# The inverse root of a layer norm taken by GpSimd in two parts of four chunks, with the shift made for one part alone

### What is the reference?

```python
def _layernorm(x, g, b):
    mu = jnp.mean(x, axis=-1, keepdims=True)
    var = jnp.mean(jnp.square(x - mu), axis=-1, keepdims=True)
    return (x - mu) * jax.lax.rsqrt(var + LN_EPS) * g + b

for i in range(4):
    xs = _layernorm(x.reshape(b * t, p, d), ln_s_g[i], ln_s_b[i])
    x_s = _attention(xs, w_qkv_s[i], w_out_s[i], b_out_s[i]).reshape(b, t, p, d)
    xt = (x + x_s).transpose(0, 2, 1, 3).reshape(b * p, t, d)
    xt = _layernorm(xt, ln_t_g[i], ln_t_b[i])
    x_t = _attention(xt, w_qkv_t[i], w_out_t[i], b_out_t[i])
    x_t = x_t.reshape(b, p, t, d).transpose(0, 2, 1, 3)
    x = _layernorm(x_s + x_t, ln_f_g[i], ln_f_b[i]) + x
# then: x = conv input + x; t = x + moe(layernorm(x))
```

### Which lines change?

GpSimd takes the power of columns 4 to 7 (the chunks that ScalarE normalises) in one instruction and that of columns 0 to 3 in a second one, and signals after each, so `rstd_ready` counts two for each layer norm. VectorE waits for the first alone, makes the shift for columns 4 to 7 alone, then waits for the second and normalises its chunks 0 to 3. All other readers of rstd wait for both. ScalarE, as before, waits for the shift.

```diff
                 if q.step == "stats":
                     pool.wait_ge(var_ready, q.nth + 1)
-                    nc.gpsimd.tensor_tensor(rstd[:, q.nth % 4, :], veps[:, q.nth % 4, :], mhalf[:, :],
-                                            ALU.pow).then_inc(rstd_ready, 1)
+                    for cols in (slice(HC // 2, HC), slice(0, HC // 2)):
+                        nc.gpsimd.tensor_tensor(rstd[:, q.nth % 4, cols], veps[:, q.nth % 4, cols], mhalf[:, cols],
+                                                ALU.pow).then_inc(rstd_ready, 1)
...
-                    dve.wait_ge(rstd_ready, stat.nth + 1)
                     if q.kind != C:
+
+                        dve.wait_ge(rstd_ready, 2 * stat.nth + 1)
+                        late = slice(HC // 2, HC)
                         nc.vector.scalar_tensor_tensor(
-                            out=shift[:, shift_row(q.kind, q.half), :], in0=mv[:, of, :, 0], scalar=-1.0,
-                            in1=rstd[:, slot, :], op0=ALU.mult, op1=ALU.mult).then_inc(shift_ready, 1)
+                            out=shift[:, shift_row(q.kind, q.half), late], in0=mv[:, of, late, 0], scalar=-1.0,
+                            in1=rstd[:, slot, late], op0=ALU.mult, op1=ALU.mult).then_inc(shift_ready, 1)
+                    dve.wait_ge(rstd_ready, 2 * stat.nth + 2)
                     for c in range(HC if q.kind == C else HC // 2):
                         last = nc.vector.tensor_scalar(dst[:, c, 0:P], src[:, c, :], mv[:, of, c, 0:1],
                                                        rstd[:, slot, c:c + 1], ALU.subtract, ALU.mult)
...
                     dve.wait_ge(fin_step, finals)
-                    dve.wait_ge(rstd_ready, stat.nth + 1)
+                    dve.wait_ge(rstd_ready, 2 * stat.nth + 2)
...
                     stat = STEPS["stats", q.layer, E, q.half, 0]
-                    dve.wait_ge(rstd_ready, stat.nth + 1)
+                    dve.wait_ge(rstd_ready, 2 * stat.nth + 2)
```

### What does the profiler show before the change?

One profiled execution on the slowest core, in us unless ns is written; L12 is line 12 of the kernel. 1 busy time (PEld: TensorE's weight loads), 2 busy tenths in 40 slices (PEclk: granted clock), 3 DMA queues, 4 the chain that ended last, 5 costly groups with the idle time before them and its releaser, 6 DMA issues.

```text
span 634.3 us, 19975 instructions
## 1 busy us (share of the span) xinstructions
PE 515.0 (81%) x8256; PEld 443.5 (70%) x8256; DVE 448.8 (71%) x1302; ACT 324.2 (51%) x539; POOL 252.9 (40%) x199
## 2 busy tenths in 40 slices
PE   6778898888898887978898788797877736999991
PEld 5577777677777766776677677576756636999991
DVE  3767848979884888797858978883889566434444
ACT  2535854395377437736754485367453404333430
POOL 5423701461271142524603361282152471777751
PEclk9969979899996998999989899996995757999997
DMA  5000007300000100000001000000004013124314
GB/s 150 3 1 2 3 2 248 118 3 19 2 3 3 35 2 2 3 19 2 3 3 35 3 2 19 2 4 1 2 3 134 32 50 91 53 76 129 118 35 149
DMA packets 17847, 24.74 MB, mean 39 GB/s; under 512 B 2880, under 2 KB 12480, under 8 KB 17696
## 3 DMA queue, kind: packets, MB, share of 16 engines
q1 hardware_dynamic: 15264, 18.30, 9.5%
q0 software_dynamic: 2496, 5.18, 2.4%
HBM read 17.25 MB, written 9.33 MB: 42 GB/s over the span
## 4 chain that ended last, share of the span: by engine, by line
PE 42%; DVE 32%; ACT 10%; POOL 6%; issue 6%; DMA 2%; SPq 0%; DVEq 0%; ACTq 0%; POOLq 0%
PE turn L727 8%; PE score L1016 7%; PE small L1028 6%; DVE stats L1050 6%; PE small L911 3%; DVE rope L1171 3%; ACT k L658 3%; POOL rstd L530 3%; PE score L803 3%; DVE top L1200 3%; PE small L963 3%; DVE prob L1202 3%; POOL dispatched L577 2%; PE score L861 2%; DVE x_nrm L1104 2%
## 5 line engine op out<-in xcount | busy, mean ns | idle before, releaser
L530 POOL TENSOR_TENSOR rstd<-veps,mhalf 128x8 f32<-128x8 f32 x28 | 46.3, 1653 | 229.0 <-DVE veps L1093 225.1
L727 PE MATMUL turn<-ident,prob 128*128 128x128 f32 x384 | 61.9, 312 | 15.9 <-ACT prob L665 8.2
L1200 DVE TENSOR_REDUCE top<-score 128x16 f32<-128x1024 f32 (+1 forms) x48 | 58.5, 1218 | 20.2 <-PE score L861 19.9
L727 PEld LDWEIGHTS turn<-ident,prob 128*128 128x128 f32 x384 | 49.3, 160 | 24.6 <-issue 9.3
L675 ACT ACTIVATE probT<-turn 128x512 f32<-128x512 f32 x64 | 35.9, 598 | 50.9 <-PE turn L727 50.8
L1202 DVE TENSOR_TENSOR prob<-score,top 128x1024 f32<-128x1024 f32 x48 | 58.8, 1224 | 1.6
L665 ACT ACTIVATE prob<-prob 128x1024 f32<-128x1024 f32 x48 | 50.1, 1056 | 13.0 <-DVE prob L1202 12.8
L1016 PE MATMUL score<-xT,w_now 128*128 128x128 f32 x368 | 50.5, 283 | 4.0 <-issue 3.0
L586 POOL DMA_INDIRECT answers<-y_sb,home x46 | 44.5, 968 | 21.1 <-DVE y_sb L1337 12.5
L713 ACT ACTIVATE hT<-score 128x512 f32<-128x512 f32 x46 | 27.5, 597 | 48.5 <-PE score L1016 48.4
L1016 PEld LDWEIGHTS score<-xT,w_now 128*128 128x128 f32 x368 | 46.3, 198 | 4.8 <-issue 4.4
(11 more groups left out here) (140 smaller groups left out, 1179.2 us busy)
## 6 DMA issues: line engine op xcount, KB each, us to landing
w_all<-in_w SPq DMA_DIRECT2D x2, 2048.0 KB, 14.2
dispatched<-in_slots_init SPq DMA_DIRECT2D x2, 1518.0 KB, 10.1
slots<-dispatched SPq DMA_DIRECT2D x6, 396.0 KB, 4.8
pairs<-answers SPq DMA_DIRECT2D x8, 256.0 KB, 3.9
ws<-in_w_s SPq DMA_DIRECT2D x4, 257.0 KB, 2.8
wt<-in_w_t SPq DMA_DIRECT2D x4, 257.0 KB, 2.6
vec<-in_vec_in SPq DMA_DIRECT2D x4, 256.0 KB, 3.8
out_x<-x_in SPq DMA_DIRECT2D x8, 128.0 KB, 1.9
```

Source lines behind the costliest of these rows:

```text
L530: nc.gpsimd.tensor_tensor(rstd[:, q.nth % 4, :], veps[:, q.nth % 4, :], mhalf[:, :], ALU.pow).then_inc(rstd_ready, 1)
L727: last = nc.tensor.transpose(turn[:, u % 2, j * P:(j + 1) * P], src, ident[:, :])
L1200: nc.vector.tensor_reduce(tops, mine, AX_X, ALU.max).then_inc(top_ready, 1)
```

### What were the times without the change?

| What | Value |
|---|---|
| Time, median of 3 runs | 638.36 us (634.07 to 640.95) |
| The profiled execution | 636.09 us, its span 634.3 us |
| TensorE busy | 515.0 us, 81% |
| VectorE busy | 448.8 us, 71% |
| ScalarE busy | 324.2 us, 51% |
| GpSimd busy | 252.9 us, 40% |
| Chain that ended last | PE 42%, DVE 32%, ACT 10%, POOL 6% (rstd L530 3%) |
| GpSimd's powers (L530) | 28 of 1,653 ns, 46.3 us |
| GpSimd's additions x_bias (L561), 128 x 1,024 | 16 of 2,356 ns |

### Faster or slower?

New time over old: 1.0074, so slower.

The kernel after takes 640.83 us (median of 20 runs, 636.91 to 645.50), the kernel before beside it 637.63 us (median of 20). The ratio is 1.0074 with a 95% interval of 1.0052 to 1.0095, so the change costs about 4.7 us (3.3 to 6.1). The ratio is not the plain quotient of the two medians, which lie 3.2 us apart; the two means lie 3.9 us apart (640.96 and 637.07 us).

The account below looks back on a forecast made before the run. It took VectorE's leading chunks, which need both powers, as the bound: 0.23 us fixed cost less 0.08 us shift, 12 x 0.15 = 1.8 us at most, about 1.2 us staying: 639.5 us, range 635 to 646 us.

Parts of the forecast that it names:

- no change beyond 1%: Whole kernel: time stays within 1%, chance 0.81; faster by over 1% 0.06, slower by over 1% 0.13.
- ScalarE's early start is worth nothing: Layer norms: ScalarE starts up to 0.8 us earlier, but VectorE's four chunks lead and still need both parts.
- The size of the fixed cost: Second GpSimd power: 0.18 us from additions plus 0.05 us between instructions, 0.23 us; with the shift's 0.08 us gained, net 0.15 us.
- the 12 waits on the root: 12 of 28 places where VectorE waits for the root lose 0.15 us each; at the others nothing changes.
- The sum: Whole kernel: 12 x 0.15 = 1.8 us at most; part falls into other waits, about 1.2 us stay.
- The way to a much slower kernel: If the power's 1.65 us is mostly fixed, 12 times 1.57 us gives +19 us, 657 us; slower by over 1% 0.13.

### Why the prediction's time came out inside its range, and which steps of it missed

**The outcome.** The kernel became slower by 0.74% (0.52 to 0.95%), about 4.7 us, inside the forecast of no change beyond 1%; the forecast time was 639.5 us, the measured median 640.83 us. The time is near because the whole effect is small beside 638 us. The effect itself was forecast at 1.2 us against 3.2 us (medians) to 4.7 us (ratio) measured, and the forecast was counted from a median of three runs that lay 0.7 us above the later one of twenty (638.36 and 637.63 us): that part is luck. The main cause is the fixed cost of the second power: two powers of four columns take 2.00 us where one of eight took 1.65 us, and VectorE's first chunk waits for both. With the power split and the shift of all eight columns made behind both parts, so that nothing starts early, the kernel still lost 0.92% (0.58 to 1.26%), and with the power whole and only the narrower shift kept the ratio was 0.9999 (0.9962 to 1.0036).

**That ScalarE's early start is worth nothing: right.** ScalarE's chunks start 0.64 us earlier after the power's start, and its copy of the transposed (turned) chunks still waits for TensorE's turn of VectorE's chunks; the idle time ahead of the copy grew from 0.15 to 1.06 us. With the shift made behind both powers, ScalarE's chunks started 0.98 us later again and the copy moved by 0.08 us, just what the shift takes between the power and VectorE's chunks. The forecast had the early start at up to 0.8 us, half of the power; it is 0.64 us, as the first part carries the fixed cost too. The stretch that was read for this is the second norm of that half in the third layer (of x_mid, ahead of the temporal attention), not its first; the reading holds for it as it stands.

**The size of the fixed cost: missed.** The forecast took 0.18 us from GpSimd's additions and 0.05 us for a gap between two instructions, 0.23 us together. There is no such gap: two powers of 1,007 ns take 2.00 us together. And the power has a larger fixed cost: medians of 1,646, 1,007 and 691 ns for eight, four and two columns give 0.16 us per column and 0.37 us fixed. Two powers take 0.35 us more than one (2.00 and 1.65 us); less the shift's 0.08 us, VectorE's chunks come 0.27 us later and not 0.15 us. The Trainium skill, GPSIMD Engine Reference, section 3.1, names what stands around each GpSimd instruction: a dispatch, which is a broadcast to its eight cores and a look-up by the software of each, and a join on the slowest of the eight. A fixed part in each instruction here agrees in kind; but what all instructions share can be no more than the addition's 0.18 us of the power's 0.37 us, and no run here says what the rest is.

**That only the 12 waits on the root count, and nothing changes elsewhere: missed.** The forecast said that at the other 16 powers VectorE comes later than both parts. In the norm behind the attention the power runs beside VectorE's 2.18 us of subtractions. Before, it ended 0.33 us ahead of them, and VectorE went on 2.30 us after the variance (veps) was started; with two powers it goes on after 2.43 us in half 0 of three layers, and 0.40 us later than before in the last layer. One more power stands between two sends of GpSimd, which moved by 0.36 us. The list of waits on the root in the kernel before shows none of these, since cover that is only just enough shows as no wait. With this norm's powers in four parts and all others whole the kernel lost 1.42% (0.84 to 1.99%), so these powers are on the path once their 0.33 us of cover is used up.

**The sum.** On the chain that ended last there are eight norms ahead of the attentions at 0.27 us, the input's norm at 0.34 us, the norms behind the attention at 0.8 us together and the send at 0.36 us: 3.7 us, inside the measured 3.3 to 6.1 us. The nine norms at the head of this list are nine of the 12 waits that were forecast; the other three are not on that chain. The forecast had 1.8 us at most and let a third of it fall into other waits. Nothing shows such a discount: with half of the roots left out, 0.63 us less at ten places of the chain came out as 6.2 us less (4.1 to 8.3). The 1 us between 3.7 and 4.7 us is not resolved, and it may be noise: the medians lie 3.2 us apart and the means 3.9 us. The mean granted clock is 0.9121 over the runs after and 0.9125 over those before, so the clock doesn't explain it; whether GpSimd's other work, later by 0.36 us behind each power, adds something was not tried.

**The way to a much slower kernel.** It needed a power that is mostly fixed, and the power is fixed for 0.37 us of 1.65. With four powers of two columns, where the fixed part is paid four times, the loss was 2.65% (2.02 to 3.27%).

### What carries over to other kernels?

Splitting an instruction so that one consumer starts early pays only if that consumer's part leads; if the other part leads, it pays the fixed cost of the second instruction. Take the fixed part from that same operation at two widths, as other operations of the engine can have half of it. Where work of another engine covers a wait, compare the two lengths before calling it free: the list of waits shows nothing until the cover is gone.

### What did the runs show of the hardware?

GpSimd's power costs 0.16 us for each column of 128 values and 0.37 us fixed, where its addition costs 2.1 ns for each column and 0.18 us fixed (0.452 us for 128 columns, 2.356 us for 1,024): with so few columns the width matters far more than I had thought, and leaving four of eight out made the power 0.63 us shorter (1.65 and 1.02 us).

The same power of two columns takes longer beside VectorE's subtractions of the norm behind the attention, each of which reads two tensors of SBUF. The tile's row for four powers beside them (only that norm's powers in four parts), and for four ahead of an attention (all powers in four parts), where VectorE adds a tensor of SBUF to one of PSUM and then waits (min/median/max ns):

```profile
L533 POOL TENSOR_TENSOR rstd<-veps,mhalf x4: 692/768/814, 236.2 to 238.5; 128x2 f32<-128x2 f32 x4
```

```profile
L532 POOL TENSOR_TENSOR rstd<-veps,mhalf x4: 689/692/699, 346.6 to 348.6; 128x2 f32<-128x2 f32 x4
```

Four in a row take 2.97 us there and 2.66 us here. VectorE hardly pays: its subtractions take 346 to 348 ns each beside the power (kernel before, second layer's half 0) and 343 to 345 ns where no GpSimd power or addition runs (last layer's half 1). Beside an addition of GpSimd over 1,024 columns it is another matter. In the last layer's half 0 of the kernel before, seven of the eight subtractions take 339 to 341 ns and one takes 2,458 ns; it ends at 476.37 us, just behind the addition (476.21 us):

```profile
473.64 4.30 DVE L1104 SCALAR_TENSOR_TENSOR x_nrm<-x_sum,mv,vec 128x128 f32<-128x128 f32 x8
473.78 2.43 POOL L567 TENSOR_TENSOR x_bias<-x_bias,x_in 128x1024 f32<-128x1024 f32 x1
```

The Trainium skill, SBUF — State Buffer, "SBUF: two separate sides", says that a VectorE instruction with two SBUF inputs and a GpSimd instruction that reads SBUF lock one pair of ports for the whole instruction, and the loser waits for the other to end. Beside the addition the trace agrees in full. Beside the power it does not: the slowest power took 0.12 us more, less than the 0.34 us that one subtraction of VectorE takes, and no subtraction waited for the power's 1.68 us. There the measurement decides: as far as these times show, the power doesn't hold the pair from its start to its end.
